# Gathers of x in the stage of counts: tied to histogram batches and joins, or run behind their own landings

### Which function is being tuned?

```python
edge_index = jnp.stack([src, dst])
h = jnp.maximum(_layernorm(x, axis=-1), 0.0)
x = x + _L0_gnn_ref(h, edge_index, ...)     # two layers of attention over the edges, and
                                            # over one loop per node; then h @ Wf + bf
h = jnp.maximum(_layernorm(x, axis=-1), 0.0)
x = x + _L1_gnn_ref(h, edge_index, edge_type_8, ...)
...

def _gat_layer(x, src, dst, W, a_s, a_d, b, heads, outc):
    h = (x @ W).reshape(N, heads, outc)
    alpha_s = (h * a_s).sum(-1)
    alpha_d = (h * a_d).sum(-1)
    e = jax.nn.leaky_relu(alpha_s[src] + alpha_d[dst], SLOPE)
    ...
    out = jax.ops.segment_sum(h[src] * alpha[:, :, None], dst, num_segments=N)
    return out.reshape(N, heads * outc) + b
```

### What was edited?

The holds on `hist_ok` and `act_ok` before the gathers go away. In their place stands the helper that the other streams of gathers already use: gather s waits until the batch of eight gathers two batches back has landed. The bound on the number of gathers goes with the holds.

```diff
@@ -451,7 +451,6 @@
             SUB = 16
             NSUB = C // SUB
-            assert T - 2 * NB <= 6 * NSUB
             PER = Q // SUB
@@ -494,12 +493,7 @@
                     for s in range(T):
-                        part, turn_no = divmod(s - 2 * NB, 6)
-                        joins = 4 * part + (0, 1, 1, 2, 3, 3)[turn_no]
-                        if part < 0 and s % 2 == 0 and s >= 4:
-                            hold(pool, hist_ok, s // 2 - 1)
-                        elif joins > 0 and turn_no not in (2, 5):
-                            hold(pool, act_ok, joins)
+                        paced(pool, gat_in, s)
                         pool.indirect_dma_start(pay[:, s, 8:PAY], None, x,
                                                 bass.IndirectOffsetOnAxis(gidx[:, s:s + 1], 0)
                                                 ).then_inc(gat_in[s // BATCH], 16)
```

### Where does the old version spend its time?

How to read it: one execution, slowest core, us unless ns; L and a number is a source line. 1 busy time by engine, 2 the same in 40 slices (tenths; PEclk the granted TensorE clock), 3 DMA queues, 4 the chain that set the end, 5 groups by cost and what they waited for, 6 DMA issues and landing times. The chain is left out here.

```text
span 8250.2 us, 50266 instructions
## 1 busy us (share of the span) xinstructions
PE 3222.4 (39%) x13056; PEld 2480.5 (30%) x13056; DVE 3672.8 (45%) x8866; ACT 1167.7 (14%) x1912; POOL 4269.9 (52%) x3949
## 2 busy tenths in 40 slices
PE   5799999931154104520077303541111110111232
PEld 2588755520143103410066302431111110101121
DVE  8533399950166216750034204784424217312464
ACT  0244445410032003300011000110000000000000
POOL 5444366657600675047700475217888881677555
PEclk9655699955566555555556555665555555555676
DMA  1011122211100212111022111122222223211011
GB/s 35 20 45 45 49 66 68 66 29 10 9 14 13 59 22 63 54 29 14 14 88 88 57 17 37 53 77 32 47 30 49 23 15 125 77 16 19 30 43 54
DMA packets 283389, 350.45 MB, mean 42 GB/s; under 512 B 133518, under 2 KB 204432, under 8 KB 281970
## 3 DMA queue, kind: packets, MB, share of 16 engines
q1 hardware_dynamic: 112158, 295.24, 10.9%
q0 software_dynamic: 169376, 41.40, 6.8%
q10 hardware_dynamic: 1576, 10.60, 0.5%
HBM read 231.06 MB, written 122.29 MB: 43 GB/s over the span
## 5 line engine op out<-in xcount | busy, mean ns | idle before, releaser
L2093 POOL DMA_INDIRECT r_ring<-t_rel,idx x392 | 387.6, 989 | 751.4 <-POOLq L119 523.0
L1452 POOL DMA_INDIRECT g_ring<-t_gat,idx x392 | 396.3, 1011 | 654.5 <-POOLq L119 464.5
L2317 POOL DMA_INDIRECT acc<-l_rows,l_uniq x392 | 629.9, 1607 | 121.0 <-issue 118.8
L503 POOL DMA_INDIRECT pay<-in_x,gidx x392 | 435.7, 1112 | 444.6 <-DVE a_act_t L588 238.9
L2303 POOL DMA_INDIRECT l_ring<-t_mix,idx x392 | 424.8, 1084 | 411.3 <-POOLq L119 292.2
L1782 POOL DMA_INDIRECT r_ring<-t_rel,idx x392 | 401.9, 1025 | 407.5 <-POOLq L119 286.6
L2581 PE MATMUL ps_l<-w_rel,l_pick 128*128 128x256 f32 x784 | 254.7, 496 | 854.2 <-issue 428.8
L775 POOL DMA_INDIRECT t_sort<-pay,c_pos x392 | 405.2, 1034 | 320.4 <-DVE c_pos L841 199.4
L2540 POOL DMA_INDIRECT l_ring<-t_last,idx x392 | 394.3, 1006 | 335.4 <-ACTq L2535 209.3
L2358 PE MATMUL ps_l<-l_msg,l_alike 128*128 128x16 f32 x784 | 174.7, 373 | 987.0 <-DVE l_msg L2423 941.7
L867 PE MATMUL ps_c<-plane,c_hit 128*128 128x400 f32 x1568 | 542.5, 499 | 1.5 <-ACT c_hit L793 1.5
(11 more groups left out here) (528 smaller groups left out, 8226.7 us busy)
## 6 DMA issues: line engine op xcount, KB each, us to landing
c_rows_d<-row_dst SPq DMA_DIRECT2D x98, 256.0 KB
l_keys<-row_at SPq DMA_DIRECT2D x49, 512.0 KB
l_typs<-row_typ SPq DMA_DIRECT2D x49, 512.0 KB
g_hs<-t_gat SPq DMA_DIRECT2D x30, 660.0 KB
acc<-r_zero SPq DMA_DIRECT2D x60, 320.0 KB
t_rel<-r_row SPq DMA_DIRECT2D x30, 640.0 KB
r_hs<-t_rel SPq DMA_DIRECT2D x30, 640.0 KB
d_gain<-acc SPq DMA_DIRECT2D x30, 640.0 KB
```

Of the source, the lines that this page charges most:

```text
L503: pool.indirect_dma_start(pay[:, s, 8:PAY], None, x, bass.IndirectOffsetOnAxis(gidx[:, s:s + 1], 0)).then_inc(gat_in[s // BATCH], 16)
L1452: pool.indirect_dma_start(ring[:, s % (NR * QN), :], None, t_gat2, bass.IndirectOffsetOnAxis(idx2[:, s:s + 1], 0)).then_inc(gat_in[s // BA ...
L2093: pool.indirect_dma_start(ring[:, s % (NR * QN), :], None, t_rel2, bass.IndirectOffsetOnAxis(idx2[:, s:s + 1], 0)).then_inc(gat_in[s // BA ...
L2317: pool.indirect_dma_start(acc[r], bass.IndirectOffsetOnAxis(uniq[:, s:s + 1], 0), rows[:, (s // ES) % RR, s % ES, :], None, compute_op=ALU.add
```

### How fast was the old version?

| | |
|---|---|
| time, median of 3 runs | 8244.61 us (8215.33 to 8283.44) |
| profiled execution, its own time | 8252.01 us |
| its span in the trace | 8250.2 us |
| busy PE / VectorE / ScalarE / GpSimd | 3222.4 / 3672.8 / 1167.7 / 4269.9 us |
| gathers of x (line 503), 392 | 435.7 us busy, 1112 ns each, 444.6 us idle before them |

### What happened to the run time?

Change in run time: +4.0%.

| | before | after |
|---|---|---|
| time, median of 10 runs | 8247.85 us (8215.33 to 8290.84) | 8676.35 us (8516.53 to 8715.09) |
| ratio | | 1.0403, 95% interval 1.0346 to 1.046 |
| profiled execution, span | 8250.2 us | 8667.8 us |

The change makes the kernel slower, by 4.0% by the ratio and by 5.2% by the medians. The ten times after spread over 2.3%, those before over 0.9%.

The account below looks back on a forecast made before the run. VectorE was taken to bound the histogram, TensorE the joins. Holds removed 0 us, denser gathers 5 us, index arithmetic 2 us and a like amount back gave net about 0: 8245 us, range 8200 to 8292.

Parts of the forecast that it names:

- GpSimd bounds neither part; VectorE bounds the histogram, TensorE the joins.: Histogram and joins: VectorE is busy for all of a 50 us histogram window, TensorE for 95 to 99% in the joins.
- Beside the histogram a gather takes 1.71 us, so the holds hardly restrain it, little can change, and their removal costs 0 us.: Histogram: 1.41 us plus 0.30 us to issue per gather, against one per 1.56 us in the window; holds removed 0 us.
- Beside the joins the denser gathers cost some 5 us.: First half of the joins: twice as many gathers, at most some 50 ns on 100 of them, 5 us.
- The gathers end near 600 us instead of 947.: Joins: 270 gathers run free need 338 us from about 260 us; the end about 350 us earlier lies off the path.
- In the second half, without gathers, a like amount comes back.: Second half of the joins: with no gathers left, an amount like the losses is regained, net about 0.
- The way to a slower kernel is TensorE's clock, to about 8306 us.: Joins: denser gathers lower TensorE's granted clock from 0.59 to 0.50, so 340 us take 401 us.

### Why was the prediction wrong?

It forecast 8245 us and no change, since the gathers lie off the path. The path has two parts: the histogram, in which TensorE multiplies tiles that VectorE writes, batch by batch, and then the joins, TensorE's dense multiplications.

- *GpSimd bounds neither part; VectorE bounds the histogram, TensorE the joins.* Right for the kernel before, and the last join did lie behind the last gather.
- *Beside the histogram a gather takes 1.71 us, so the holds hardly restrain it, little can change, and their removal costs 0 us.* This is the step that failed. The 1.71 us was no property of the gather: the same 50 us window held 32 gathers, one per 1.56 us, and with VectorE at rest a free stream runs at one per 1.25 us. And at that rate it holds TensorE back, for which the sum had no term: a histogram batch took 39.2 us instead of 3.0, and the histogram 473 us longer. **The main cause of the slowdown is this: beside free gathers at one per 1.25 to 1.4 us TensorE got through about one weight load or matmul per 1.40 us.** Spaced to 1.74 us by a dummy GpSimd instruction, with no hold on histogram or joins, the kernel took 8259.65 us, ratio 1.0013 to before; with that instruction cut to 0.16 us it took 8718.49 us.
- *Beside the joins the denser gathers cost some 5 us.* Wrong as well, though the changed kernel hides it, since all its gathers were issued by 589.6 us, within the histogram. With the histogram's part tied and only the joins' gathers free, the joins took 265 us longer and the kernel 8504.82 us.
- *The gathers end near 600 us instead of 947.* The last one started at 589.6 us, but that is luck: the forecast had 270 of them run free from 260 us beside the joins, and in fact all 392 ran from 67.4 us beside a starved histogram.
- *In the second half, without gathers, a like amount comes back.* The right direction: the joins, now free of gathers, took 664.7 instead of 696.5 us.
- *The way to a slower kernel is TensorE's clock, to about 8306 us.* The side was named, with the wrong mechanism. The granted clock did fall, from 1.00 to 0.53 in the histogram, but behind an idle TensorE; at 0.53 its 14 matmuls took under 5 us of the 39.

What the holds did can be read in the trace before. At 200 us its gathers went from one per 1.72 to one per 1.33 us, and from 216 us on TensorE's batches came late. Then two gathers waited, for 3.47 and 2.52 us, and the hold on the batches is the only wait that the code has ahead of a gather there; by 239.81 us the batches were on time again. GpSimd, and below it TensorE, in their timelines of the kernel before:

```profile
229.13 0.94 POOL L503 DMA_INDIRECT pay<-in_x,gidx  x1 [3.47 <-remote]
...
237.22 0.94 POOL L503 DMA_INDIRECT pay<-in_x,gidx  x1 [2.52 <-PE ps_a L606]
```

```profile
221.24 4.82 PE L606 MATMUL ps_a<-a_lo,a_hi 128*128 128x400 f16 x14 [5.46 <-issue]
231.72 7.09 PE L606 MATMUL ps_a<-a_lo,a_hi 128*128 128x400 f16 x28 [5.65 <-DVE a_lo L521]
239.81 2.53 PE L606 MATMUL ps_a<-a_lo,a_hi 128*128 128x400 f16 x14 [0.99 <-issue]
```

With no hold and a wait for landings ahead of every eighth gather, the same histogram stayed healthy until the gathers sped up at 200 us; TensorE then idled 5.5, 14.1 and 34.2 us before successive batches, the stall lasted, and that kernel took 8604.47 us. So here the holds stopped the stream when TensorE fell behind.

Without them a loop keeps the stall going: VectorE waits for TensorE, and without VectorE's writes a gather takes 0.94 us and not up to 1.41, so the stream stays dense until it ends. What starts it is not shown: in both kernels the rise at 200 us came while VectorE wrote on without a pause. A start at different moments would fit the wide spread of the times after, 8516 to 8715 us; when the stall set in in each of those executions was not read.

The kernel before also shows the stall itself, in the next stage but one, whose gathers had no hold but their own landings: they come 1.25 us apart, and TensorE (PE, PEld) gets through one instruction per 1.40 us:

```profile
1984.29 0.58 PE L1150 MATMUL ps_g<-g_mix_t,w_half 96*96 96x256 f32 x1 [2.20 <-issue]
1984.48 0.94 POOL L1113 DMA_INDIRECT ring<-t_gat,src_i  x1 [0.30 <-issue]
1985.69 0.23 PEld L1150 LDWEIGHTS ps_g<-g_mix_t,w_half 96*96 96x96 f32 x1 [2.57 <-issue]
1985.73 0.94 POOL L1113 DMA_INDIRECT ring<-t_gat,src_i  x1 [0.30 <-issue]
```

So the mechanism stood in the trace from which the forecast was made. Whether spacing the gathers would pay there, no run tried.

The port between VectorE and GpSimd was the rival. The Trainium skill ("SBUF — State Buffer", section "Who interferes with whom") says that VectorE in its two-port modes and GpSimd lock each other out. The traces show that the two slow each other here: 0.94 against up to 1.41 us for a gather, 275 against 609 ns for one of VectorE's writes beside the dummy instruction of 500 columns; in which mode VectorE ran, no trace shows. But the rival explains neither the joins that starved beside free gathers, where VectorE was busy for 1.30 of 100 us, nor the kernel with spaced gathers, as fast as before with GpSimd busy for 90%. The same section says of the ports: "PE and ACT never wait on anyone." TensorE did wait beside gathers, one instruction per 1.40 us; no run shows that it waited at a port, so the two need not contradict.

Left open: which part of a gather holds TensorE back (descriptor writing, row traffic, or the semaphore increments of its landings). No run took these apart. A rival of another kind is untested too: that the profiler's recording is what holds TensorE back. Every execution timed here was recorded, and where TensorE starves the trace loses records: each gather adds 16 to a landing count, and from 160 to 210 us the trace of the kernel after holds 73 records of landings for 40 gathers, that of the kernel before 402 for 31. No run without recording shows whether the loss is there as well. A slower stream, by a dummy instruction or by the holds, is all that was shown to help.

### What carries over to other kernels?

Before you take a hold off a stream of GpSimd gathers, ask at what rate it will then run and what only slowed it so far: here one per 1.69 us beside the histogram before (113 gathers from 67.0 to 256.4 us) cost VectorE two waits of 4.7 and 7.4 us, and one per 1.41 us with a dummy instruction of 0.16 us ahead of each (392 from 64.8 to 616.7 us) added some 435 us to the kernel. Pace it by something slower than its landings, which never held it back here: GpSimd idled 0.30 us per gather in the changed kernel, all of it "issue" (a wait for nothing that the profile shows). A hold on the progress of the engine that would starve did that before. If two engines that feed each other both sit idle with "issue" or "remote" as the reason, so with no releaser that the profile knows, look at what a third engine is doing at that moment, and run the same stretch without it.

### What did the runs show of the hardware?

All of this is read from recorded executions.

- Beside indirect gathers at one per 1.25 us, TensorE got through one weight load or matmul per 1.40 us: 39.2 us for a histogram batch of 28, 22.4 us for one of 16, and the joins' instructions 1.40 us apart. With a dummy GpSimd instruction of 0.16 us ahead of each gather, one gather per 1.28 us, it was about 20 us for 28.
- The DMA engines were nearly idle in that state: a busy share of 0.09 and 7 GB/s, against 0.21 and 56 GB/s in a healthy stretch of the joins with the gathers spaced to 1.74 us. So it is not a matter of bandwidth.
- The state builds up over some tens of microseconds: idle times of 5, 14 and 34 us before successive batches, after the gathers had sped up some 15 us earlier.
- In that state the trace keeps under 2 records of landings per gather, against 13 in the healthy histogram.
